# GpSimd issues the moves of the scaled rows; the transfers are respread; the end uses the usual sums

**Profile.** One profiled execution on the slowest core, in us unless ns is written; L12 is line 12 of the kernel. 1 busy time (PEld: TensorE's weight loads), 2 busy tenths in 40 slices (PEclk: granted clock), 3 DMA queues, 4 the chain that ended last, 5 costly groups with the idle time before them and its releaser, 6 DMA issues.

```text
span 278.1 us, 9112 instructions
## 1 busy us (share of the span) xinstructions
PE 269.2 (97%) x2215; PEld 258.9 (93%) x2215; DVE 244.1 (88%) x756; ACT 239.8 (86%) x708; POOL 179.4 (65%) x462
## 2 busy tenths in 40 slices
PE   7999999899999999999999999999999999999993
PEld 6899999799899999999999999999999999999982
DVE  2899989799989999999999999999999999997684
ACT  3579989799899999999999999999999999998761
POOL 2487667476666677667666766766676677667553
PEclk9999999999999999999999999999999999999999
DMA  5985887778878787888877888888878888873313
GB/s 147 301 204 153 264 267 231 231 226 253 256 245 257 243 253 243 267 255 257 254 251 242 260 260 256 251 257 258 241 247 265 254 256 262 261 220 126 115 75 113
DMA packets 62897, 64.51 MB, mean 232 GB/s; under 512 B 25440, under 2 KB 39072, under 8 KB 62880
## 3 DMA queue, kind: packets, MB, share of 16 engines
q1 hardware_dynamic: 62304, 64.05, 74.1%
q10 hardware_dynamic: 576, 0.26, 0.4%
HBM read 32.31 MB, written 16.78 MB: 177 GB/s over the span
## 4 chain that ended last, share of the span: by engine, by line
PE 83%; DMA 7%; ACT 3%; DVE 2%; issue 2%; POOL 1%; DVEq 0%; ACTq 0%; SPq 0%; POOLq 0%
PE ffn_ps L902 19%; PE pv_ps L895 18%; PE l_ps L957 15%; PE ctx_ps L822 10%; PE x1t_ps L963 9%; PE xt_ps L849 6%; DMA xs_r<-xs 6%; PE pt_ps L886 5%; DMA x_in<-in_x_dram 1%; ACT xs L455 1%; DVE st L604 1%; DVE xs L624 1%; POOL rstd L335 1%; ACT prob L497 0%; PE xt_ps L852 0%
## 5 line engine op out<-in xcount | busy, mean ns | idle before, releaser
L957 PE MATMUL l_ps<-m_sb,x_t 128*128 128x77 f32 x488 | 74.1, 254 | 0.1
L957 PEld LDWEIGHTS l_ps<-m_sb,x_t 128*128 128x128 f32 x488 | 71.5, 191 | 0.3 <-issue 0.3
L335 POOL TENSOR_TENSOR rstd<-ve,minus_half 128x4 f32<-128x4 f32 (+1 forms) x70 | 67.5, 965 | 5.5
L963 PE MATMUL x1t_ps<-ident,x 128*128 128x128 f32 x244 | 66.5, 273 | 0.0
L895 PE MATMUL pv_ps<-ctx_v,p_t 77*128 77x256 f32 x252 | 64.8, 379 | 0.0
L455 ACT ACTIVATE xs<-x_in,shift,rstd 128x256 f32<-128x256 f32 x118 | 63.9, 591 | 0.0
L331 POOL TENSOR_TENSOR ve<-st,eps 128x4 f32<-128x4 f32 (+1 forms) x70 | 14.2, 203 | 75.4 <-DVE st L604 75.2
L685 DVE SCALAR_TENSOR_TENSOR x<-pv_ps,recip,x_in 128x256 f32<-128x256 f32 x126 | 54.6, 476 | 0.4 <-PE pv_ps L895 0.3
L604 DVE BATCH_NORM_STATS2 st<-x_in 128x6 f32<-128x512 f32 x64 | 44.0, 687 | 4.8 <-DMA x_in<-in_x_dram 4.8
L391 POOL TENSOR_TENSOR y<-ffn_scaled,x 128x256 f32<-128x256 f32 x62 | 45.7, 736 | 1.8 <-DVE neg_max L673 1.1
L604 DVE BATCH_NORM_STATS2 st<-x 128x6 f32<-128x512 f32 x64 | 44.0, 687 | 3.2
(11 more groups left out here) (103 smaller groups left out, 441.4 us busy)
## 6 DMA issues: line engine op xcount, KB each, us to landing
x_in<-in_x_dram SPq DMA_DIRECT2D x64, 256.0 KB, 3.5
out_dram<-y SPq DMA_DIRECT2D x63, 256.0 KB, 2.3
xs_r<-xs SPq DMA_DIRECT2D x58, 256.0 KB, 2.6
ctx_v<-in_ctx_dram SPq DMA_DIRECT2D x32, 154.0 KB
mask_in<-in_mask_BxSxS_ik_dram SPq DMA_DIRECT2D x32, 154.0 KB, 2.7
ctx_sq<-in_ctx_dram SPq DMA_DIRECT2D x120, 40.0 KB, 2.5
wq_raw<-in_L_xattn_W_dram ACTq DMA_DIRECT2D x1, 256.0 KB, 4.2
wf_raw<-in_L_ffn_weight_dram SPq DMA_DIRECT2D x1, 256.0 KB, 7.8
```

The lines of the kernel that those rows point to most:

```text
L335: pool.tensor_tensor(rstd[:, i, kinds], ve[:, i, kinds], minus_half[:, kinds], ALU.pow).then_inc(rstd_done, 1)
L957: ins = pe.matmul(l_ps[:, j * K:(j + 1) * K], x_t[:, r % 2, c, j * P:(j + 1) * P], m_sb[:, c, r % R], start=(c == 0), stop=(c == C - 1))
L963: ins = pe.transpose(x1t_ps[:, c, j * P:(j + 1) * P], x1[:, (r - 2) % R, j, c * P:(c + 1) * P], ident[:])
```

**Starting point.**

| what | value |
|---|---|
| time, median of 3 | 280.25 us (279.44 to 280.66) |
| the profiled execution | 279.9 us, span 278.1 us |
| busy over the span | PE 97%, VectorE 88%, ScalarE 86%, GpSimd 65% |
| mean ns of one: `ve` / `rstd` / `y` on GpSimd | 203 / 965 / 736 |
| GpSimd idle until VectorE's moments (L604) | 75.2 us in all, 67 times |
| TensorE idle until the moved rows have landed | 1.9 us in all, 3 times, longest 1.2 us |
| issue to landing of the move `xs_r<-xs`, 256 KB | 2.3 / 2.6 / 4.8 us (least, median, most), 58 moves |
| busy share of the 16 DMA engines in 140 to 180 us | 0.80, all on one queue |

**Reference program.**

```python
def layernorm(x):                       # over the last axis
    m, v = mean(x), var(x)
    return (x - m) / sqrt(v + 1e-5)

q      = einsum('bsd,od->bso', layernorm(x), W) + b
logits = einsum('bqd,bkd->bqk', q, ctx) + (1 - mask) * -1e9
x      = x + tanh(g_xattn) * einsum('bqk,bkd->bqd', softmax(logits), ctx)
x      = x + tanh(g_ffn) * einsum('bsi,oi->bso', layernorm(x), sign(W_ffn))
```

**Patch.** GpSimd issues the move of the rows of r+2 on its own queue, between the sum `ve` and the power `rstd` of its slot, and waits for those rows ahead of the sum. SyncE's slot starts with the store of r-4, then loads `x`; masks go to the odd slots and the squares are cut two and two. At the end the last sequences but one use the same split of the sums as all the others, ScalarE issues one of the stores, and the last store is whole.

```diff
@@ -251,13 +251,10 @@
                     sp.dma_start(ctx_sq[i * B:(i + 1) * B, h].rearrange("p h r c -> p h (r c)"),
                                  keys).then_inc(sq_loaded[h], DMA)
-            def move_xs(t0, n):
-                i = n % 2
-                sp.wait_ge(xs0_done, t0 + n + 1)
-                sp.wait_ge(xs1_done, t0 + n + 1)
-                sp.dma_start(xs_r[:, i].bitcast(F32), xs[:, n % R]).then_inc(xs_moved[i], DMA)
+            def store(t0, n):
+                sp.wait_ge(y_done, t0 + n + 1)
+                sp.wait_ge(y_last_done, t0 + n + 1)
+                sp.dma_start(out_rows[t0 + n], y[:, n % R]).then_inc(y_stored[n % R], DMA)
             load_x(0, 0)
             load_ctx(0, 0)
@@ -274,47 +271,35 @@
             def slot(t0, r):
                 t = t0 + r
-                if moves(t0, r + 2):
-                    move_xs(t0, r + 2)
-                if r % 2 == 0 and exists(t0, r + 4):
-                    at_least(sp, pv_psum, t - 2)
-                    at_least(sp, negmask_done, t - 2)
-                    load_ctx(t0, r + 4)
-                    load_mask(t0, r + 4)
+                if exists(t0, r - 4):
+                    store(t0, r - 4)
                 if exists(t0, r + AHEAD):
                     at_least(sp, x1_done, t - 1)
                     load_x(t0, r + AHEAD)
+                if r % 2 == 0 and exists(t0, r + 4):
+                    at_least(sp, pv_psum, t - 2)
+                    load_ctx(t0, r + 4)
+                if r % 2 == 1 and exists(t0, r + 3):
+                    at_least(sp, negmask_done, t - 3)
+                    load_mask(t0, r + 3)
                 if r % 2 == 0 and exists(t0, r + 6) and squares(t0, r + 6):
                     at_least(sp, keys_done, t + 4 if not isinstance(t, int) or t >= 2 else 0)
-                    load_squares(t0, r + 6, range(1))
+                    load_squares(t0, r + 6, range(G // 2))
                 if r % 2 == 1 and exists(t0, r + 5) and squares(t0, r + 5):
-                    load_squares(t0, r + 5, range(1, G))
-                if exists(t0, r - 3):
-                    i = (r - 3) % R
-                    sp.wait_ge(y_done, t - 2)
-                    sp.wait_ge(y_last_done, t - 2)
-                    sp.dma_start(out_rows[t - 3], y[:, i]).then_inc(y_stored[i], DMA)
+                    load_squares(t0, r + 5, range(G // 2, G))
             pipeline(sp, slot)
-            def store_whole(n):
-                sp.dma_start(out_rows[n], y[:, n % R]).then_inc(y_stored[n % R], DMA)
-            sp.wait_ge(y_done, NB - 3)
-            sp.wait_ge(y_last_done, NB - 3)
-            store_whole(NB - 4)
-            sp.wait_ge(y_done, NB - 1)
-            store_whole(NB - 2)
-            for j in range(T):
-                sp.wait_ge(y_done, NB + j)
-                sp.dma_start(out_rows[NB - 1, :, j], y[:, (NB - 1) % R, j]).then_inc(y_stored[(NB - 1) % R], DMA)
-            sp.wait_ge(y_last_done, NB - 1)
-            store_whole(NB - 3)
+            for n in range(NB - 5, NB - 2):
+                store(0, n)
+            sp.wait_ge(y_done, NB + 1)
+            sp.dma_start(out_rows[NB - 1], y[:, (NB - 1) % R]).then_inc(y_stored[(NB - 1) % R], DMA)
             for i in range(R):
-                sp.wait_ge(y_stored[i], DMA * (NB // R + (T - 1) * (i == (NB - 1) % R)))
+                sp.wait_ge(y_stored[i], DMA * (NB // R))
         @block.gpsimd
         def _(pool):
@@ -395,6 +380,16 @@
                 pool.wait_ge(mask_loaded[n % N // 2], landed(t0, n))
                 pool.wait_ge(logits_done, t0 + n - 1)
+            def rows_there(t0, n):
+                pool.wait_ge(xs0_done, t0 + n + 1)
+                pool.wait_ge(xs1_done, t0 + n + 1)
+            def move_xs(t0, n):
+                i = n % 2
+                pool.dma_start(xs_r[:, i].bitcast(F32), xs[:, n % R]).then_inc(xs_moved[i], DMA)
             def slot(t0, r):
                 t = t0 + r
@@ -409,8 +404,12 @@
                     pool.wait_ge(stats1_done, t + 4)
                 if exists(t0, r - 2):
                     pool.wait_ge(stats2_done, t - 1)
+                if moves(t0, r + 2):
+                    rows_there(t0, r + 2)
                 if kinds.start < kinds.stop:
                     add_eps(r % R, kinds)
+                    if moves(t0, r + 2):
+                        move_xs(t0, r + 2)
                     power(r % R, kinds, t + 5)
                     pool.wait_ge(rstd_done, t + 5)
                 if first:
@@ -438,12 +437,10 @@
             norm2(NB - 3)
             last_sum(0, NB - 4)
+            last_sum(0, NB - 3)
             norm2(NB - 2)
-            last_sum(0, NB - 3)
             norm2(NB - 1)
-            pool.wait_ge(ffn_scaled_done, NB - 1)
-            pool.tensor_tensor(y[:, (NB - 3) % R, 0], ffn_scaled[:, (NB - 4) % 2], x1[:, (NB - 3) % R, 0],
-                               ALU.add).then_inc(y_last_done, 1)
+            last_sum(0, NB - 2)
         @block.scalar
         def _(act):
@@ -586,15 +583,15 @@
             exps(0, NB - 1)
             transposed_p(0, NB - 1)
             scaled_ffn(0, NB - 3)
-            act.wait_ge(y_last_done, NB - 3)
-            act.activation(ffn_scaled[:, (NB - 4) % 2], ffn_ps[0][:, 0:D], ACT.Copy,
-                           scale=c2[:, (NB - 3) % R, 0:1]).then_inc(ffn_scaled_done, 1)
             high(0, NB - 2)
             act.wait_ge(ffn_psum, NB - 2)
             for j, half in enumerate(last_halves):
                 act.wait_ge(x1t_psum, NB + j)
                 act.activation(x1_hi[:, (NB - 1) % 2, :, j * P:(j + 1) * P], half, ACT.Copy).then_inc(hi_done, 1)
+            scaled_ffn(0, NB - 2)
+            act.wait_ge(y_done, NB - 1)
+            act.wait_ge(y_last_done, NB - 1)
+            act.dma_start(out_rows[NB - 2], y[:, (NB - 2) % R]).then_inc(y_stored[(NB - 2) % R], DMA)
         @block.vector
         def _(dve):
@@ -760,15 +757,16 @@
             pipeline(dve, slot, 2)
             last = (NB - 1) % R
+            prob_recip(0, NB - 2)
+            stats2(0, NB - 3)
             logits_there(NB - 1)
             logits(NB - 1)
-            stats2(0, NB - 3)
             first_sum(0, NB - 4)
-            prob_recip(0, NB - 2)
             low(0, NB - 3)
             residual1(0, NB - 2)
+            prob_recip(0, NB - 1)
             stats2(0, NB - 2)
-            prob_recip(0, NB - 1)
+            first_sum(0, NB - 3)
             dve.wait_ge(recip_done, NB)
             dve.wait_ge(y_last_done, NB - 4)
             for j in range(T):
@@ -785,18 +783,13 @@
                                   x1_hi[:, (NB - 1) % 2, :, j * P:(j + 1) * P].bitcast(F32),
                                   ALU.subtract).then_inc(lo_done, 1)
-            def whole_sum(n, j, psum, ffn):
-                i = n % R
-                dve.wait_ge(ffn_psum, ffn)
-                dve.wait_ge(c2_done, n + 1)
-                dve.wait_ge(y_stored[i], landed(0, n - R, R))
-                dve.scalar_tensor_tensor(out=y[:, i, j], in0=psum[:, 0:D], scalar=c2[:, i, j:j + 1], in1=x1[:, i, j],
-                                         op0=ALU.mult, op1=ALU.add).then_inc(y_done, 1)
+            first_sum(0, NB - 2)
+            dve.wait_ge(c2_done, NB)
+            dve.wait_ge(y_stored[last], landed(0, NB - 1 - R, R))
             for j in range(T):
-                whole_sum(NB - 2, j, ffn_ps[j], NB - 1)
-            for j in range(T):
-                whole_sum(NB - 1, j, last_ffn[j], NB + j)
+                dve.wait_ge(ffn_psum, NB + j)
+                dve.scalar_tensor_tensor(out=y[:, last, j], in0=last_ffn[j][:, 0:D], scalar=c2[:, last, j:j + 1],
+                                         in1=x1[:, last, j], op0=ALU.mult, op1=ALU.add).then_inc(y_done, 1)
         @block.tensor
         def _(pe):
@@ -1032,18 +1025,16 @@
                 for c in range(C):
                     ins = pe.transpose(last_halves[j][:, c], x1[:, (NB - 1) % R, j, c * P:(c + 1) * P], ident[:])
                 ins.then_inc(x1t_psum, 1)
-            pe.wait_ge(ffn_scaled_done, NB - 1)
-            pe.wait_ge(hi_done, NB - 1)
-            ffn_part(NB - 2, x1_hi, range(T), ffn_ps)
-            for j in range(T):
-                pe.wait_ge(hi_done, NB + j)
-                ffn_part(NB - 1, x1_hi, range(j, j + 1), last_ffn)
-            pe.wait_ge(lo_done, NB - 1)
-            ffn_part(NB - 2, x1_lo, range(T), ffn_ps).then_inc(ffn_psum, 1)
-            for j in range(T):
-                pe.wait_ge(lo_done, NB + j)
-                ffn_part(NB - 1, x1_lo, range(j, j + 1), last_ffn).then_inc(ffn_psum, 1)
+            ffn_high(0, NB - 2)
+            pe.wait_ge(hi_done, NB)
+            ffn_part(NB - 1, x1_hi, range(1), last_ffn)
+            ffn_low(0, NB - 2)
+            pe.wait_ge(lo_done, NB)
+            ffn_part(NB - 1, x1_lo, range(1), last_ffn).then_inc(ffn_psum, 1)
+            pe.wait_ge(hi_done, NB + 1)
+            ffn_part(NB - 1, x1_hi, range(1, T), last_ffn)
+            pe.wait_ge(lo_done, NB + 1)
```

(1 more changed line is left out.)

**Outcome.** New time over old: 1.1245, so slower.

With the change the kernel takes 316.4 us (median of 10 runs, 313.0 to 320.5) against 280.15 us before (10 runs): the ratio is 1.1245, 95% interval 1.12 to 1.129. The profiled execution took 316.4 us, its span is 314.5 us.

A forecast was written before the change was run, and what follows sets the result against it. The prediction took TensorE to bound the steady part, so only its idle time at the ends could yield a gain. It summed 280.25 + 5.5 for longer slots - 1.6 at the ends to about 284 us, range 277.8 to 290.5.

The forecast's parts named there:

- TensorE is the bound, and nothing shortens its work: Steady part: TensorE busy all 40 us, in slots of 4.04 us; a gain can only come from idle time at the ends.
- The lean to "slower": Whole kernel: slower by over 0.5% given chance 0.53, faster by over 0.5% 0.3, within 0.5% 0.17.
- 284 us, 277.8 to 290.5: Whole kernel: predicted time, with the range expected to hold in 8 of 10 cases.
- The term of the sum for GpSimd's loop and the move's loop: Steady slots: each grows by 0.1 to 0.17 us, over 54 slots 5.5 to 9 us; 5.5 entered the sum.
- the move's loop: From `ve` over the move to TensorE's weight load: landing needed within 2.75 us; half of 0.35 us lost per slot.
- the landing of the move, taken as 3.1 us behind an issue right after `ve`: Move on GpSimd: SyncE's median 2.6 us landing, with the issue estimated at 0.95 instead of 0.47 us, lands near 3.1 us.
- A move that no longer queues behind other transfers may save 0.7 us: Early part: saves 0.7 of the 1.9 us that TensorE waits for landings.
- GpSimd's own loop: `ve` to `shift1`, ScalarE's scaling, rows ready again: 3.2 us plus the issue, 4.15 us with 0.95; hidden below about 0.85.
- The ends: Both ends of the kernel: 1.6 us saved, about 0.9 behind the last sums and 0.7 in TensorE's early waits.
- The way to the other side: GpSimd's issue takes 0.6 us or less, its queue lands rows sooner, both loops keep slack, only ends count: 278.5 us.

**Why the prediction was wrong: the landing was sized too short, and a queue of its own made it longer.**

**The outcome and its main cause.** The change made the kernel 12.45% slower by the ratio, 316.4 against 280.15 us, because the moves of the scaled rows land late and TensorE stands until they do. On SyncE's queue the move was the first transfer of its slot, was issued 0.39 us ahead of GpSimd's sum `ve` and landed in 2.6 us (median). On GpSimd's queue it is issued 0.45 us behind the start of `ve`, shares the 16 DMA engines with SyncE's store and loads and lands in 3.5 us. TensorE's matmuls waited 27.5 us for it in all, against 1.9 us. With the moves alone put back on SyncE, all else of the change kept, the kernel took 277.3 us.

**"TensorE is the bound, and nothing shortens its work": right for the kernel before.** With the change the bound is the way of the move; TensorE is idle for 4.3 of 40 us in the steady part.

**The lean to "slower": right; "284 us, 277.8 to 290.5": wrong by 32 us.** The term of the sum for GpSimd's loop and the move's loop was 5.5 us, the lower end of its own 5.5 to 9 us, and the runs have about 38 us there, the distance by the ratios between the whole change (1.1245) and the kernel with the moves alone put back (0.989).

**The step that failed: the landing of the move, taken as 3.1 us behind an issue right after `ve`.** The prediction kept the 2.6 us of SyncE's queue and added only the longer issue. Measured in the steady window from 140 to 180 us are a landing of 3.6 us (median; 3.1 to 4.5, on average 3.7) and an issue that starts 0.45 us behind the start of `ve`, not 0.20 us. Together with the start of TensorE's weight load that makes 4.26 us on average from `ve` to the transposes, where the kernel before left 2.95 us (153.26 to 156.21). Halved, since this loop spans two slots, the 1.31 us make 0.66 us per slot; measured from move to move are 4.70 us instead of 4.04, also 0.66 us more. So the form of that loop was right and its landing mis-sized. With SyncE's loads held back, and the moves still on GpSimd, the same reckoning holds: 3.37 us from `ve` to the transposes give 0.21 us per slot, and the slots measured 4.28 us, 0.24 us more.

**"A move that no longer queues behind other transfers may save 0.7 us": wrong in sign.** At the head of its slot on SyncE's queue the move had little ahead of it: it landed in 2.6 us where the store of the slot before had been issued 0.70 us ahead (the kernel before), and in 2.3 us where the store follows (the moves put back, the new spread kept). What the other queue took away was that place. Three runs show it. With the moment of issue tied to `ve` but the queue left to SyncE, the move landed in 2.3 us and the kernel took 280.2 us. Issued by ScalarE on a hardware queue of its own it landed in 3.5 us, just as on GpSimd's, and the kernel took 310.1 us. And with the moves on GpSimd but SyncE's loads held until about 1.85 us behind the move, it landed in 2.8 us and the kernel took 296.3 us: by the ratios (1.0585 against 1.1245) some 18 us come from the loads beside the move alone. The Trainium skill, "DMA: Bandwidth & Descriptors", section "Issuing engines are not separate DMA queues", says that transfers started by ScalarE, SyncE or GpSimd all run on the same 16 engines and interleave there, and that issuing from several engines saves only the time of the issue. The traces agree: 3.5 us on either second queue beside the loads, against 2.3 us at the head of SyncE's.

**GpSimd's own loop (scales, ScalarE's scaling, rows back), "3.2 us plus an issue of 0.95 us, hidden below 0.85 us": near.** The issue took 0.60 us with 0.25 us ahead of it: the power started 0.88 us behind `ve` instead of 0.08 us. With the moves on SyncE and a tiny move of 128 x 2 numbers issued by GpSimd at the same place, the kernel took 283.6 us, 6.4 us above the run without it. In its profiled execution slots grew from 4.04 to 4.16 us, and 1.9 us came after the last sum. GpSimd does not wait for the scaled rows in that run, so it prices the issue and not this loop as the change closes it.

**The ends, "1.6 us saved": right in sign, too small, and with a cost left out.** The respread transfers and the new end, with the moves on SyncE, gave 0.989 (0.9845 to 0.9944), 2.9 us by the medians. TensorE's early waits for moves, 1.9 us, went away wholly where 0.7 us were counted, and the part behind the last transposes of moved rows took 15.7 instead of 16.3 us where 0.9 us were counted. In the change as a whole 1.9 us are lost again behind the last sum (5.1 us to the end of the span instead of 3.2 us), as the closing DRAIN of GpSimd's program takes 5.6 us once GpSimd has issued transfers, and 0.8 us where it has not. The prediction had no term for it.

**The way to the other side.** The prediction's strongest way to a faster kernel asked for an issue on GpSimd of 0.6 us or less and a sooner landing. The issue came out at 0.60 us; the landing went the other way.

**How the loss divides, by the ratios of the runs to the kernel before:** from 0.989 with the moves on SyncE to 1.014 with GpSimd's tiny issues, about 7 us; to 1.0585 with the real move on that queue, later and beside the store, about 12.5 us more; to 1.1245 with the loads beside it too, some 18.5 us more. These are steps between kernels and not costs that simply add up, as the move's loop takes over from GpSimd's. What the later issue does alone was not tried, but an estimate can be made from the traces: 0.45 us to the issue and the 2.3 us of an undisturbed landing are 2.8 us, just under the 2.95 us that the kernel before left, so the later issue alone should cost little; issued 0.22 us earlier than that on SyncE's queue, the kernel took 280.2 us, 2.9 us above the 277.3 us. That makes the store beside the move the likeliest cause of most of the 12.5 us, which is not shown: no run held back the store, and none issued on GpSimd ahead of its waits for the moments.

**What to carry to other kernels.**

In this kernel a transfer that TensorE needs in every slot did best at the head of the slot on the queue that also carries the bulk (277.3 us); a queue of its own put it beside the loads (310.1 and 316.4 us). Moving such a transfer to another engine's queue asks for two measurements first, the slack between its landing and its first use, and what other queues have in flight in that stretch. The busy share of the DMA engines did not tell how long a single transfer takes: the move landed in 2.6 us at a share of 0.80 and in 3.6 us at 0.71. Nor does TensorE's idle time alone tell the loss: with the loads held back it was idle for 0.7 of 40 us and still did 316 matmuls instead of 340.

**What the runs showed of the hardware.**

- A GpSimd issue of a 128-partition move takes 0.61 us (median 615 ns for 256 KB, 613 ns for 1 KB), with 14.0 us of idle time just ahead of 56 of the 58 issues of the change, 0.25 us each; its length does not depend on the bytes here. SyncE's issue took 0.47 us, ScalarE's 0.47 us.
- In the best case the 256 KB move lands 2.3 us after its issue on each of the three queues. The difference of the queues shows only beside other traffic.
- Once GpSimd has issued transfers, the closing DRAIN of its program ends 4.8 us behind GpSimd's last sum, though its last transfer had been issued some 15 us before the DRAIN began; it took 5.6 us with the whole change, with the tiny moves and with the loads held back, and 0.8 us with the moves on SyncE or on ScalarE. Since it ends last, these kernels end 5.1 us behind their last sum instead of 3.2 us. With the old end of the kernel the difference is 0.7 us (3.8 against 3.2), as GpSimd's last sum ends 1.2 us earlier than VectorE's there.
